# A graph layer and a mixture of experts on one core: the node tiles' lift with the weights as the moving side, its bias on VectorE

### What does this kernel compute?

```python
h = silu(layernorm(node @ W_n1 + b_n1) * g + b)      # node: 3125 x 384, from the edge sums
x = x + (h @ W_n2 + b_n2 + layernorm(x))             # 3125 x 256
xf = layernorm(x)
H = gelu(xf @ W1 + b1)                               # 3125 x 1024: the lift
probs = softmax(H @ Wg + bg)                         # 8 experts
e = argmax(probs)
out = x + probs[e] * (H @ Wd[e] + bd[e])             # each node through its own expert
```

### Which lines change?

The lift's operands change sides: the turned features of the tile stand, and 512 columns of W1 move for each half, so the result is rows of nodes. VectorE adds b1 from a copy that is broadcast over the partitions (it lies in a free part of `recs`) and writes `hr`. ScalarE applies Gelu to `hr` in place, and `hr` is stored. TensorE turns the rows after Gelu, and ScalarE copies the turned blocks to `hh`, which the router's product reads. `gate` moves from the head of TensorE's second quarter to the end of its third, `logits` to the fourth; the lists of ScalarE and VectorE change as shown. The counts of loads waited for, and the path for the case in which a bin of edges overflows, follow; they are left out here.

```diff
@@ -139,6 +139,8 @@
         xwin = [take(3 * P // 2).bitcast(BF16).rearrange("p (j c) -> p j c", j=3) for _ in range(4)]
         pairf, val, inv, posb = (take(TILES) for _ in range(4))
         shr = take(TILES).bitcast(I32)
+
+        b1bc = hid[:, 0:HID // D, :]
         xnt = hid.rearrange("p t (k n) -> p t k n", k=2)
 
         sl_ohs = [hid[:, TB * n:TB * n + TB, 0:BW].rearrange("p b (k w) -> p b k w", w=W) for n in range(2)]
...
@@ -442,6 +443,7 @@
             def load_w1():
                 sp.wait_ge(s["sl_ps"], len(SUMS))
                 sp.dma_start(w1_sb[:, :, :], w1.rearrange("(k p) h -> p k h", p=L)).then_inc(s["ld_w1"], 16)
+                sp.dma_start(b1bc, b1.rearrange("(a k d) -> a k d", a=1, d=D).broadcast_to([L, HID // D, D])).then_inc(s["ld_w1"], 16)
 
             def fused():
                 for t in range(NT):
...
@@ -709,44 +710,39 @@
                 act.wait_ge(s["g4_ps"], t + 1 + 1)
                 act.activation(g4[:, :], ps[5][:, D:D + L], ACT.Copy).then_inc(s["g4_sb"], 1)
 
-            def gelus(bank, out_, lo):
-                for m in range(HALF):
-                    done = act.activation(out_[:, lo + m, :], ps[bank][:, m * L:(m + 1) * L], ACT.Gelu, bias=b1c[:, lo + m:lo + m + 1])
-                return done
-
-
             def gelu(h):
                 def run(t, par):
-                    act.wait_ge(s["h_ps"], 2 * t + h + 1)
-                    act.wait_ge(s["g4_ps"], t + 1)
-                    gelus(6 + h, hh, h * HALF).then_inc(s["h_sb"], 1)
+                    row = hr[par][:, h * HALF * L:(h + 1) * HALF * L]
+                    act.wait_ge(s["hb_v"], 2 * t + h + 1)
+                    act.activation(row, row, ACT.Gelu).then_inc(s["h_sb"], 1)
                 return run
 
 
-            def hidden_rows(h):
+            def hidden_cols(h):
                 def run(t, par):
                     act.wait_ge(s["hr_ps"], 2 * t + h + 1)
-                    if t >= 2 and h == 0:
-                        act.wait_ge(st_h[par], 16 * (t // 2))
-                    act.activation(hr[par][:, h * HALF * L:(h + 1) * HALF * L], ps[6 + h][:, :], ACT.Copy).then_inc(s["hr_sb"], 1)
+                    act.wait_ge(s["g4_ps"], t + 1)
+                    if h == 0 and t >= 1:
+                        act.wait_ge(st_h[1 - par], 16 * ((t - 1) // 2 + 1))
+                    act.activation(hh[:, h * HALF:(h + 1) * HALF, :].rearrange("p j n -> p (j n)"), ps[6 + h][:, :], ACT.Copy).then_inc(s["hr_sb"], 1)
                 return run
 
             def store_rows(t, par):
                 act.wait_ge(s["y_read"], t + 1 + 1)
                 act.dma_start(rows[t * L:(t + 1) * L, HID:HID + D], res[:, t, :]).then_inc(s["rows_out"], 16)
-                act.wait_ge(s["hr_sb"], 2 * t + 2 + 2)
+                act.wait_ge(s["h_sb"], 2 * t + 2 + 2)
                 act.dma_start(rows[t * L:(t + 1) * L, 0:HID], hr[par]).then_inc(st_h[par], 16)
 
             def fused():
-                stages((((7, hidden_rows(0), 0), (2, squares, 0)), ((7, gathered, 0), (7, hidden_rows(1), 0), (4, turned_h, 0), (6, gelu(0), 0)),
-                                   ((7, store_rows, 0),),
-                                   ((3, silu, 0), (6, gelu(1), 0), (5, turned_x, 0))))
+                stages((((7, hidden_cols(0), 0), (7, gelu(1), 0), (2, squares, 0)), ((7, hidden_cols(1), 0), (4, turned_h, 0), (6, gelu(0), 0)),
+                                   ((7, gathered, 0), (7, store_rows, 0)),
+                                   ((3, silu, 0), (5, turned_x, 0))))
...
@@ -983,8 +979,8 @@
             def turn_h(t, par, alone=0):
                 pe.wait_ge(s["sil_out"], t + 1 + 2)
                 pe.wait_ge(s["tx_sb"], t + 1 + alone)
-                if not alone and not (isinstance(t, int) and t < 3):
-                    pe.wait_ge(s["g4_sb"], t - 1)
+                if not alone and not (isinstance(t, int) and t < 4):
+                    pe.wait_ge(s["g4_sb"], t - 2)
                 turn(hs[par], 5).then_inc(s["th_ps"], 1)
 
 
...
@@ -999,13 +995,6 @@
                 done.then_inc(s["y_ps"], 1)
 
 
-            def hidden(out_, a, lo):
-                for m in range(HALF):
-                    for k in range(2):
-                        done = nc.tensor.matmul(out_[:, m * L:(m + 1) * L], w1_sb[:, k, (lo + m) * L:(lo + m + 1) * L],
-                                                a[:, k, :], start=(k == 0), stop=(k == 1))
-                return done
-
             def turn_x(t, par, alone=0):
                 pe.wait_ge(s["xf_ready"], t + 1)
                 pe.wait_ge(s["th_sb"], (min(t + 2, NT) if isinstance(t, int) else t + 2 - alone) + 1)
...
@@ -1018,22 +1007,25 @@
                     pe.wait_ge(s["tx_sb"], t + 1 + 2)
                     pe.wait_ge(s["hr_sb"], 2 * t + h + 1)
                     if not (isinstance(t, int) and t):
-                        pe.wait_ge(s["ld_w1"], 16)
-                    hidden(ps[6 + h], hx[par], h * HALF).then_inc(s["h_ps"], 1)
+                        pe.wait_ge(s["ld_w1"], 32)
+                    for k in range(2):
+                        done = nc.tensor.matmul(ps[6 + h][:, :], hx[par][:, k, :], w1_sb[:, k, h * HALF * L:(h + 1) * HALF * L],
+                                                start=(k == 0), stop=(k == 1))
+                    done.then_inc(s["h_ps"], 1)
                 return run
 
-            def turn_back(h):
+            def turn_g(h):
                 def run(t, par):
                     pe.wait_ge(s["h_sb"], 2 * t + h + 1 + 2)
                     for m in range(HALF):
-                        done = nc.tensor.transpose(ps[6 + h][:, m * L:(m + 1) * L], hh[:, h * HALF + m, :], ident[:, :])
+                        done = nc.tensor.transpose(ps[6 + h][:, m * L:(m + 1) * L], hr[par][:, (h * HALF + m) * L:(h * HALF + m + 1) * L], ident[:, :])
                     done.then_inc(s["hr_ps"], 1)
                 return run
 
             def gate(t, par, alone=0):
-                pe.wait_ge(s["h_sb"], 2 * t + 2 + 2)
+                pe.wait_ge(s["hr_sb"], 2 * t + 2 + 2)
                 pe.wait_ge(s["tx_sb"], (min(t + 2, NT) if isinstance(t, int) else t + 2 - alone) + 2)
-                pe.wait_ge(s["th_sb"], (min(t + 3, NT) if isinstance(t, int) else t + 3 - 2 * alone) + 1)
+                pe.wait_ge(s["th_sb"], (min(t + 4, NT) if isinstance(t, int) else t + 4 - 3 * alone) + 1)
                 pe.wait_ge(s["g4_sb"], t + 1)
                 for m in range(HID // L):
                     g = m % 4 * (L // 4)
@@ -1048,9 +1040,9 @@
 
             def fused():
                 stages((((0, sums(0), 0), (2, up, 0)),
-                        ((7, gate, 0), (7, turn_back(1), 0), (3, n1, 0), (6, lift(0), 0), (4, turn_h, 0)),
-                        ((0, sums(1), 0), (4, n2, 0), (7, logits, 0)),
-                        ((6, lift(1), 0), (6, turn_back(0), 0), (5, turn_x, 0))))
+                        ((7, turn_g(1), 0), (3, n1, 0), (6, lift(0), 0), (4, turn_h, 0)),
+                        ((0, sums(1), 0), (4, n2, 0), (7, gate, 0)),
+                        ((6, lift(1), 0), (7, logits, 0), (6, turn_g(0), 0), (5, turn_x, 0))))
 
 
             def spill_sums(c, q):
...
@@ -1554,6 +1546,13 @@
                 if h:
                     dve.wait_ge(s["sil_in"], h[0] + 1)
 
+            def biased(h):
+                def run(t, par):
+                    dve.wait_ge(s["h_ps"], 2 * t + h + 1)
+                    dve.tensor_tensor(hr[par][:, h * HALF * L:(h + 1) * HALF * L].rearrange("p (k d) -> p k d", d=D),
+                                      ps[6 + h][:, :].rearrange("p (k d) -> p k d", d=D), b1bc[:, 2 * h:2 * h + 2, :], ALU.add).then_inc(s["hb_v"], 1)
+                return run
+
             def there(t, par):
                 return (t, par) if not isinstance(t, int) or 0 <= t < NT else None
 
@@ -1575,8 +1574,8 @@
                 dve.tensor_tensor(lg[:, bass.ds(t, 1), :], ps[4][:, D:D + NE].unsqueeze(1), bgr[:, :].unsqueeze(1), ALU.add).then_inc(s["g_read"], 1)
 
             def fused():
-                stages((((1, pairx, 0), (4, swish, 0)), ((-1, hot, 0),), ((0, add_last(0), 0), (3, norm_in, 5)),
-                        ((3, norm_out, 2), (0, add_last(1), 0), (2, norms, 0))))
+                stages((((1, pairx, 0), (7, biased(1), 0), (4, swish, 0)), ((-1, hot, 0),), ((0, add_last(0), 0), (3, norm_in, 5)),
+                        ((6, biased(0), 0), (3, norm_out, 2), (0, add_last(1), 0), (2, norms, 0))))
 
 
             def spill_tile(c):
```

More of the change, by code:

```diff
@@ L233, in gnn_moe @@
         bn2 = sb("bn2", [L, D])
-        b1c = sb("b1c", [L, HID // L])
         w1_flat = sb("w1_sb", [L, 2 * HID])
@@ L279, in gnn_moe @@
             nx_ready up_ps left_sb up_sb red_sb n1_ps n1_read ln_m ln_e ln_r ln_v sil_in tanh_out sil_out th_ps th_sb y_ps y_read
-            xf_ready tx_ps tx_sb h_ps h_sb hr_ps hr_sb g4_ps g4_sb g_ps g_read
+            xf_ready tx_ps tx_sb h_ps hb_v h_sb hr_ps hr_sb g4_ps g4_sb g_ps g_read
```

(15 more changed lines are left out.)

### What did one profiled run look like?

The page is one execution under the profiler, slowest core; times in us unless marked ns, Lnnn a source line. Parts: engine busy times, 40 slices in busy tenths (PEclk is TensorE's granted clock), DMA queues, the critical chain, the costliest instruction groups (busy, mean ns, idle before and its releaser), DMA issues.

```text
span 1093.8 us, 20423 instructions
## 1 busy us (share of the span) xinstructions
PE 781.1 (71%) x6926; PEld 645.9 (59%) x6927; DVE 718.9 (66%) x1840; ACT 331.8 (30%) x772; POOL 499.2 (46%) x542
## 2 busy tenths in 40 slices
PE   2554662343678776767764679999999984799895
PEld 2442532232557665645553458888888874688784
DVE  5879869677688888788886677676767526022211
ACT  2223241311232222221110125555555552122210
POOL 0377777777777777667775010101010110244422
PEclk9865685555565668665565689999999996699988
DMA  8788285666444444444431302232322761355541
GB/s 267 203 222 236 61 226 124 166 178 171 127 111 135 124 129 116 118 131 116 119 84 55 97 24 83 76 102 77 102 78 78 257 234 49 104 186 171 173 132 50
DMA packets 110027, 144.71 MB, mean 132 GB/s; under 512 B 45167, under 2 KB 79429, under 8 KB 109799
## 3 DMA queue, kind: packets, MB, share of 16 engines
q1 hardware_dynamic: 69623, 80.91, 27.5%
q0 software_dynamic: 18880, 37.96, 11.2%
q10 hardware_dynamic: 21424, 24.56, 6.8%
HBM read 79.50 MB, written 64.52 MB: 132 GB/s over the span
## 4 chain that ended last, share of the span: by engine, by line
PE 59%; DVE 20%; issue 9%; POOL 6%; DMA 3%; ACT 2%; ACTq 0%; POOLq 0%; DVEq 0%; SPq 0%
PE bank L886 13%; PE bank L1120 9%; PE bank L1005 8%; POOL sorted_edges L502 5%; PE bank L969 3%; DVE arena L1292 3%; PE bank L978 3%; PE bank L947 3%; DVE work L1303 3%; PE bank L843 3%; PE bank L866 3%; PE bank L1110 2%; PE bank L998 2%; PE bank L1029 2%; DVE work L1308 2%
## 5 line engine op out<-in xcount | busy, mean ns | idle before, releaser
L502 POOL DMA_INDIRECT sorted_edges<-work x416 | 410.0, 986 | 181.8 <-issue 167.0
L886 PE MATMUL bank<-recs,w_sb 80*64 80x144 f32 (+2 forms) x912 | 114.7, 431 | 67.1 <-DVE arena L1362 27.9
L886 PEld LDWEIGHTS bank<-recs,w_sb 80*64 80x64 f32 (+2 forms) x912 | 96.4, 214 | 81.8 <-issue 81.8
L515 POOL TENSOR_SCALAR v<-mv 128x2 f32<-128x2 f32 x27 | 10.5, 387 | 264.3 <-DVE mv L1533 224.2
L1120 PE MATMUL bank<-arena 128*128 x464 | 109.5, 391 | 4.8 <-issue 4.8
L1005 PE MATMUL bank<-work,w_sb 128*128 128x128 f32 x800 | 99.3, 278 | 0.0
L1120 PEld LDWEIGHTS bank<-arena 128*128 128x128 f32 x464 | 89.1, 197 | 17.2 <-issue 5.3
L1292 DVE TENSOR_SCALAR arena<-keys,arena 128x101 bf16<-128x101 bf16 x416 | 98.8, 337 | 0.1
L598 ACT ACTIVATE arena<-bank,from_p 128x1024 bf16<-128x1024 f32 x52 | 57.6, 1109 | 132.7 <-PE bank L816 115.3
L1005 PEld LDWEIGHTS bank<-work,w_sb 128*128 128x128 f32 x800 | 95.1, 192 | 1.2
L843 PE MATMUL bank<-arena,uppb 128*128 128x101 bf16 x416 | 40.4, 265 | 71.0 <-DVE work L1303 71.0
(11 more groups left out here) (223 smaller groups left out, 1422.4 us busy)
## 6 DMA issues: line engine op xcount, KB each, us to landing
arena<-in_edge_rows SPq DMA_DIRECT2D x26, 584.0 KB
sorted_edges<-work SPq DMA_DIRECT2D x8, 1850.0 KB
node_rows<-arena ACTq DMA_DIRECT2D x25, 512.0 KB, 4.6
arena<-in_L_ffn_Wd SPq DMA_DIRECT2D x8, 1024.0 KB, 14.5
arena<-sorted_edges SPq DMA_DIRECT2D x25, 296.0 KB, 4.0
sorted_edges<-work POOLq DMA_INDIRECT x416
w_sb<-sorted_edges SPq DMA_DIRECT2D x19, 296.0 KB, 3.0
sorted_edges<-work SPq DMA_DIRECT2D x3, 1665.0 KB
```

Source lines behind the costliest of these rows:

```text
L502: gp.indirect_dma_start(out=srt[:, :], out_offset=bass.IndirectOffsetOnAxis(ap=posi[:, c * CHUNK + t:c * CHUNK + t + 1], axis=0), in_=rec[ ...
L886: done = nc.tensor.matmul(ps[3 + q // 2][h * P:(h + 1) * P, q % 2 * BW:(q % 2 + 1) * BW], sl_ring[n % SL_RING][0:CAPS[part], b, 0:P], sl_o ...
```

### What were the times without the change?

| what | value |
|---|---|
| median of 3 runs | 1094.97 us (1093.61 to 1100.99) |
| the profiled execution | 1095.49 us, its span 1093.8 us |
| busy in the span | TensorE 71%, VectorE 66%, ScalarE 30%, GpSimd 46% |
| the node tiles | from about 640 to 905 us of the span |
| busy from 780 to 820 us | TensorE 40.00 us, VectorE 28.57, ScalarE 21.37; granted TensorE clock 1.00 |
| Gelu of 128x128 (L714), mean | 371 ns, 8 for a tile |
| copy of 128x512 to `hr` (L731), mean | 634 ns, 2 for a tile |
| addition of 128x288 with PSUM on VectorE (L1485), mean | 449 ns |
| VectorE's wait for `n1` before L1511, and for GpSimd before L1548 | 1.64 us and 1.00 us for a tile |

### What happened to the run time?

New time over old: 1.0274, so slower.

The changed kernel takes 1126.23 us in the median (1123.67 to 1130.87, 4 runs) against 1096.03 us (1093.61 to 1100.99, 4 runs): ratio 1.0274, 95% interval 1.0223 to 1.0326. It is 30 us slower.

A forecast was written before the change was run, and what follows sets the result against it. The round through the late store's landing, 12.0 us, was to bound the node tiles above TensorE's 10.65 us. 1095 + 27 (24 rounds) + 12 (last rounds) gave about 1134 us, range 1102 to 1164.

The forecast's parts named there:

- this round: Lift to next first node product, through the late store's landing: 12.65 us, or 12.0 with faster landing, above TensorE's 10.65.
- The landing time: Store of the hidden rows: 4.7 us median before, perhaps nearer 4 us as the edge slots' load starts well ahead.
- the term: Node tiles' store round: 1.1 us more than 10.87 for 24 rounds, 27 us in all.
- The last tiles: Last rounds, TensorE with little other work and expert weights loading beside the stores: some 12 us added.
- TensorE's own saving: Lift in eight 512-column passes, 3.45 us: about 0.2 us saved a tile, some 5 us in all; limit 10.65 us.
- VectorE and ScalarE: VectorE gains two additions of about 0.6 us and keeps slack; ScalarE loses four short Gelus per half.
- The two additions: On VectorE, about 0.6 us, one inside its 1.00 us wait for GpSimd.

### Why the prediction held, and where its steps missed

**The main cause: the store of tile t-1 is waited for before the copy of tile t, and it is issued late.** The changed kernel waits one tile sooner for its store, and the store comes behind the gate product, which has moved behind the second layer. That closes a round: lift, edge sums, second layer, gate, gathered copy, store until it lands, copy, Gelu, turning, first node product. One such round took 11.46 us, with 3.58 us of it for the landing, against 10.87 us for a tile before; the longest took 13.92 us, with 5.05 us for the landing. With the wait alone moved to the engine that writes the buffer again, the kernel took 1100.71 us instead of 1126.23; with the wait kept and the store issued some 6 us sooner it took 1099.8 us. So 25.5 of the 30 us are this wait. The forecast of 1134 us (1102 to 1164) with slower as the likely outcome rested on this round, and held: 1126.23 us. The mechanism was right; that the total came within 8 us was in part luck, as the sizes below show.

**The landing time.** The store was expected to land in 4.0 us, an estimate from the 4.7 us of before. In the middle of the stage it landed in 3.5 us in the median (2.74 us at 865 us, where TensorE hardly waited). The reason given, that the load of the edge slots now starts ahead of the store (by 2.0 us, 806.19 and 808.22 us), agrees with the runs. In the kernel before they start together:

```profile
786.07 0.45 ACTq L738 DMA_DIRECT2D node_rows<-arena  x1
786.17 11.19 SPq L439 DMA_DIRECT2D arena<-sorted_edges  x2
```

With TensorE's order alone changed the load starts 2.2 us ahead (804.41 and 806.62 us), and the same store landed in 2.8 us in the median where it took 4.7. Why it is 2.8 us there and 3.5 in the changed kernel is open. The round was put at 12.0 us and took 11.46 in the one traced at 803 us and 11.06 where the store was in time. Over some 20 rounds the loss was 12.5 us, 0.63 each, where 1.1 us for each of 24 rounds, 27 us, had been forecast: the term was twice too large. And 5.0 of these 12.5 us are not the store's, as they stay when the wait is mended; the wait's own part in the middle is 7.5 us.

**The last tiles.** They were given 12 us, without a sum behind it, and lost 23.7. Here the step was too small. The store needed 7.30 us when the expert weights loaded beside it, TensorE stood still for 4.87 us, and the first node product behind that gap ran at half pace (2.56 us for 1.30), as the granted clock fell to 0.90 from 860 to 900 us and 0.85 from 900 to 940. With the weights loaded only after all stores, the last six rounds took 54.5 us instead of 67.2; with the wait moved, and the weights beside, 47.8; the kernel before had 43.5. That the clock falls behind a gap was not in the sum. It is no small part: of the 19.4 us between 67.2 and 47.8, 11.5 are longer idle times of TensorE ahead of the turning after Gelu (18.6 us in sum against 7.1), and some 7 us, an estimate from the starts of the same groups in the two traces, are products behind these gaps that ran slow. The two errors, 27 for 12.5 and 12 for 23.7, nearly cancelled in the total. In the Trainium skill, the page "DMA: Bandwidth & Descriptors", section "Issuing engines are not separate DMA queues", says that transfers started by ScalarE, SyncE or GpSimd run on the same 16 DMA engines and interleave. The trace agrees: ScalarE's store went from 3.5 us in the median to 7.30 beside SyncE's loads.

**TensorE's own saving.** Eight wide passes of 512 columns were put at 3.45 us, at the rate of 0.217 us for 256 columns (which makes 3.47, and is the rate of the first node layer's products `n1`, not of the second layer's), about 0.2 us less than before for a tile, with the rest of the round unchanged, 10.65 us. The lift did become shorter, 3.53 us, 0.12 us less by the starts. But with TensorE fully busy and no wait for a store, the tile took 11.06 us, 0.2 us more than before. The step that failed is that the order of the products costs nothing: the kernel before with the new order alone, and the old narrow lift, took 11.20 us for a tile. The order costs 0.33 us and the wide products with what stands beside them give back 0.14, and 10.87 + 0.33 - 0.14 = 11.06. What became longer are the products beside seams with smaller weights: a load of weights sits idle for 0.33 us ahead of the gate product and for 0.20 us behind it, now in a place of its own between two products of 128 by 128, and the turning that took its place behind `up` waits 0.33 us where it waited 0.20. The Trainium skill, page "TensorEngine Tiling (Array Packing)", section "Key Properties", states that a change of tiling mode, not just of tile, drains TensorE. The idle times at these seams agree with it in kind; no run here changed the shape of the weights alone, so that this is the whole of the 0.33 us is argued and not shown.

**VectorE and ScalarE.** The two additions took 0.68 us each, against 0.6 forecast, and one fell into VectorE's wait for GpSimd, which shrank from 1.00 to 0.40 us, as expected. Neither engine bounds the middle of the stage. In the last rounds, where TensorE has less to do, the way through addition, Gelu and turning shows by itself: 1.48 us of idle ahead of the turning, where the kernel before has 0.90 ahead of the gate product. With the wait mended these rounds lose 4.3 us in sum. With the middle's 5.0 us that makes the 9 us of the stage that stayed when the wait was mended; what lies around the stage was 1.3 us shorter in that trace, and by the medians the kernel stays 4.9 us slower than the one before, ratio 1.0053 (1.0024 to 1.0081).

### What carries over to other kernels?

Put a wait for a store at the instruction that overwrites the buffer, and issue the store as soon as its data are complete; a wait that is placed one step ahead of its need can become a round of its own when the store is issued late, and here it cost most where other transfers ran beside it. When one engine is full, count its round from start to start in a trace with the new order: the same products in another order took 3% longer here, more than the wider products saved. Look at the first and last rounds of a pipeline apart from its middle, because waits that the middle hides come out there.

### What did the runs show of the hardware that was not expected?

The same store of 512 KB landed in 4.7 us (before), 3.5 us (changed), and 2.6 us (issued early), all medians of 700 to 880 us, and in 2.8 us from 660 to 850 us with TensorE's order alone changed. What starts beside it changes with each of these kernels, and the slowest landings, 7.3 to 8.1 us, lie beside the loads of the weights. A gap of 4.87 us on TensorE was followed by a first node product at half pace (2.56 us for 1.30), while gaps of 1.48 us in the last tiles of the kernel with the wait moved left it at full pace (1.46 us in the timeline, where it has 2.77 us for the slow one). The length of one gap does not decide it: in the changed kernel a gap of 1.84 us at 932.65 us was followed by a lift of 3.28 us instead of 1.88, and with the expert weights late a gap of 1.85 us at 923.09 us by one of 1.88. TensorE's order alone, with the same products, changed a fully busy round from 10.87 to 11.20 us.
